# A Swin block on one core: a new order of work on all engines, an earlier fetch, a split preparation of the weights, and three PSUM banks for the last up chunks

### What is the reference?

```python
def swin_block(x, ...):
    x = x + _window_attention(_ln(x, ln1_g, ln1_b), w_qkv, pos_emb, w_out, b_out)
    h = _ln(x, ln2_g, ln2_b)
    h = gelu(h @ w_mlp1 + b_mlp1) @ w_mlp2 + b_mlp2
    return x + h

def _window_attention(x, ...):          # 49 tokens in a window, 12 heads
    x = roll(x, (-3, -3))
    q, k, v = split(x @ w_qkv)          # each cut into windows and heads
    dots = q @ k.T * 32 ** -0.5 + pos_emb[rel]      # and masks on the last windows
    return roll(softmax(dots) @ v @ w_out + b_out, (3, 3))
```

### What does the change do?

- The order of the pieces is new on TensorE, VectorE, ScalarE and GpSimd. There is one step more of running ahead.
- The load of block 1 and the identity matrix are issued ahead of the other constants; later blocks are loaded one step earlier.
- The preparation of the qkv weights is done in parts: those of q and k first, those of v after the first hT. 33 small products on the identity matrix come ahead of everything on TensorE.
- In the last block the second and third up chunks go to the banks of qk and of the scores, and don't wait for the GELU of the chunk before; the square of the third waits until one GELU is done.

```diff
-AHEAD, BEHIND = 2, 3
+AHEAD, BEHIND = 3, 3
...
+        def up_bank(b, f):
+            return (up_ps[:, 0:BTOK], qk_ps[:, 0:BTOK], s_ps[:, 0, 0:BTOK])[f if b.is_block(BLOCKS - 1) else 0]
...
+            load_block(Block(0))
+            eng.dma_start(ident[:, :], identity).then_inc(ident_loaded, 16)
+            for n in range(1, EARLY):                       # EARLY = 2
+                load_block(Block(n))
+            load_rest(eng)
             def step(s):
-                load(s + 2)
-                if (s + 2).is_block(0):
-                    load_rest(eng)
-                store(s - 3)
+                load(s + 3)
+                store(s - 2)
...
         @block.gpsimd
             def step(s):
-                rstd_2(s - 2)
-                scale_2(s - 2)
-                divide(s - 1, 1)
-                bias_x(s - 1)
-                subtract_max(s - 1, 3)
-                divide(s - 1, 2)
-                center_1(s + 1)
-                rstd_1(s + 1)
+                bias_x(s)
+                scale_1(s + 1)
+                divide(s - 1, 3)
                 if s.is_block(0):
                     fill_rest()
                 subtract_max(s, 0)
-                divide(s - 1, 3)
-                scale_1(s + 1)
+                subtract_max(s, 1)
                 divide(s, 0)
-                subtract_max(s, 1)
-                bias_x1(s - 2)
+                divide(s, 1)
+                center_2(s - 1)
+                rstd_2(s - 1)
+                scale_2(s - 1)
                 subtract_max(s, 2)
-                center_2(s - 1)
+                subtract_max(s, 3)
+                center_1(s + 2)
+                rstd_1(s + 2)
+                divide(s, 2)
+                bias_x1(s - 1)
...
         @block.scalar
             def square(b, f):
                 eng.wait_ge(up_made, b.count(CH, f + 1))
-                eng.activation(h_arg[:, up_ring(b, f)], up_ps[:, 0:BTOK], ACT.Square).then_inc(square_ready, 1)
+                if b.is_block(BLOCKS - 1) and f == 2:
+                    eng.wait_ge(gT_ready, b.count(CH, 1))
+                eng.activation(h_arg[:, up_ring(b, f)], up_bank(b, f), ACT.Square).then_inc(square_ready, 1)
...
         @block.vector
+            def split_wq_wk():
+                eng.wait_ge(qkv_loaded, 16 * QKV_LOADS)
+                gain(0)
+                gain(1)
+                bias_row(0)
+                bias_row(1)
+                lower(0)
+                lower(1)
+            def split_wv():
+                gain(2)
+                bias_row(2)
+                lower(2)
                 eng.wait_ge(zeroed, ZEROED)
...
             def step(s):
+                statistics1(s + 2)
+                add_bias(s, 0)
+                statistics2(s - 1, 0)
+                maximum(s, 0)
+                residual(s - 1, 1)
+                gelu(s - 2, 0)
+                await_statistics1(s + 2)
+                aggregate1(s + 2)
+                add_bias(s, 1)
+                maximum(s, 1)
+                softmax_sum(s, 0)
+                statistics2(s - 1, 1)
+                reciprocal(s, 0)
+                residual(s - 1, 2)
+                tanh_argument(s - 2, 1)
+                hT_lower(s + 1)
+                if (s + 1).is_block(0):
+                    split_wv()
...
         @block.tensor
+            eng.wait_ge(ident_loaded, 16)
+            for _ in range(WARM_UP):                        # WARM_UP = 33
+                eng.matmul(up_ps[0:32, 0:32], ident[0:32, 0:32], ident[0:32, 0:32], start=True, stop=True)
...
             def up_chunk(b, f):
-                if some(n := b.count(CH, f)):
+                if b.is_block(BLOCKS - 1) and f > 0:
+                    eng.wait_ge(biased, b.count(PAIRS, PAIRS))
+                elif some(n := b.count(CH, f)):
                     eng.wait_ge(gT_ready, n)
...
             def step(s):
-                scores(s - 1, 2)
-                probs_times_v(s - 2, 3)
-                qk_chunk(s, 0)
-                transpose_probs(s - 1, 0, 0)
-                up_chunk(s - 3, 2)
-                qk_chunk(s, 1)
-                transpose_probs(s - 1, 0, 1)
-                project(s - 2, 3)
-                qk_chunk(s, 2)
                 probs_times_v(s - 1, 0)
                 scores(s - 1, 3)
+                qk_chunk(s, 2)
+                project(s - 1, 0)
+                transpose_probs(s - 1, 1, 1)
+                h2T_block(s - 2)
                 qk_chunk(s, 3)
                 down_block(s - 3)
                 qk_chunk(s, 4)
-                h2T_block(s - 2)
-                transpose_probs(s - 1, 1, 0)
-                project(s - 1, 0)
+                v_pair(s, 0)
+                up_chunk(s - 2, 0)
                 qk_chunk(s, 5)
-                transpose_probs(s - 1, 1, 1)
-                v_pair(s, 0)
+                v_pair(s, 1)
+                transpose_probs(s - 1, 2, 0)
+                probs_times_v(s - 1, 1)
                 if s.is_block(0):
                     pos_and_w1_row()
                 scores(s, 0)
-                probs_times_v(s - 1, 1)
-                transpose_probs(s - 1, 2, 0)
-                v_pair(s, 1)
-                up_chunk(s - 2, 0)
+                v_pair(s, 2)
                 transpose_probs(s - 1, 2, 1)
                 project(s - 1, 1)
-                v_pair(s, 2)
                 scores(s, 1)
                 probs_times_v(s - 1, 2)
                 transpose_probs(s - 1, 3, 0)
                 v_pair(s, 3)
                 up_chunk(s - 2, 1)
+                project(s - 1, 2)
                 transpose_probs(s - 1, 3, 1)
                 hT_block(s + 1)
-                project(s - 1, 2)
+                if (s + 1).is_block(0):
+                    make_row(2)
+                scores(s, 2)
+                probs_times_v(s - 1, 3)
+                transpose_probs(s, 0, 0)
+                qk_chunk(s + 1, 0)
+                project(s - 1, 3)
+                transpose_probs(s, 0, 1)
+                up_chunk(s - 2, 2)
+                qk_chunk(s + 1, 1)
+                transpose_probs(s, 1, 0)
```

More of the change, by code:

```diff
@@ L214, in build_swin_block @@
         down_made, result_ready = sem("down_made"), sem("result_ready")
+        ROW_BANKS = (o_ps[:, 0], o_ps[:, 1], pT_ps[:, :])
         QKV_LOADS, MLP_LOADS, BIAS_LOADS, OUT_LOADS = 3, 4, WS + 2, 4
@@ L231, in load_rest @@
             for sem, dst, src in (
-                (ident_loaded, ident[:, :], identity),
                 (out_loaded, bout_sb[:, :], row(b_out).broadcast_to([ROWS, DIM])),
@@ L259, in _, with load_block @@
         def _(eng):
+            def load_block(b):
+                eng.dma_start(x_in[:, b.ring(4)].rearrange("p a n -> p (a n)"),
+                              x[b.base:b.base + 1].rearrange("a p n -> (a p) n")).then_inc(x_loaded[b.ring(4)], 16)
             @stage
             def load(b):
+                if b.base < EARLY:
+                    return
                 if some(n := (b - 4).count(PAIRS, PAIRS)):
                     eng.wait_ge(x1_ready, n)
-                eng.dma_start(x_in[:, b.ring(4)].rearrange("p a n -> p (a n)"),
-                              x[b.base:b.base + 1].rearrange("a p n -> (a p) n")).then_inc(x_loaded[b.ring(4)], 16)
+                load_block(b)
             @stage
@@ L417, in _, with upper, wv_upper @@
             load_qkv_weights(eng)
-            for c in range(3):
-                eng.wait_ge(aug_ready, c + 2)
+            def upper(c, parts):
+                eng.wait_ge(aug_ready, parts)
                 eng.activation(wqkv_hi[:, INNER * c:INNER * c + INNER], wqkv_aug[:, INNER * c:INNER * c + INNER], ACT.Copy)\
                    .then_inc(w_hi_ready, 1)
+            upper(0, 3)
+            upper(1, 4)
             eng.wait_ge(zeroed, ZEROED)
+            def wv_upper():
+                upper(2, 6)
             def w1_upper():
@@ L524, in step @@
             def step(s):
-                take_qk(s, 4)
+                take_oT(s - 2, 2)
+                take_pT(s - 2, 3, 0)
+                square(s - 3, 1)
+                take_pT(s - 2, 3, 1)
+                hT_upper(s)
+                if s.is_block(0):
+                    wv_upper()
+                exponential(s - 1, 1)
+                tanh(s - 3, 1)
+                take_oT(s - 2, 3)
+                take_pT(s - 1, 0, 0)
+                take_qk(s, 0)
+                take_pT(s - 1, 0, 1)
+                take_v(s - 1, 3)
+                square(s - 3, 2)
+                take_qk(s, 1)
+                take_pT(s - 1, 1, 0)
+                take_oT(s - 1, 0)
+                hi_apart(s)
+                tanh(s - 3, 2)
+                take_qk(s, 2)
                 if (s - 2).is_block(0):
@@ L528, in step @@
                 h2T_upper(s - 2)
-                take_pT(s - 1, 1, 0)
+                exponential(s - 1, 2)
+                take_qk(s, 3)
+                exponential(s - 1, 3)
+                lo_apart(s)
+                take_pT(s - 1, 1, 1)
+                take_qk(s, 4)
```

(86 more changed lines are left out.)

### Where does the old version spend its time?

One profiled execution on the slowest core, in us unless ns is written; L12 is line 12 of the kernel. 1 busy time (PEld: TensorE's weight loads), 2 busy tenths in 40 slices (PEclk: granted clock), 3 DMA queues, 4 the chain that ended last, 5 costly groups with the idle time before them and its releaser, 6 DMA issues.

```text
span 2688.7 us, 146911 instructions
## 1 busy us (share of the span) xinstructions
PE 2652.1 (99%) x64394; PEld 2421.7 (90%) x64394; DVE 2232.8 (83%) x6028; ACT 1946.1 (72%) x4613; POOL 2100.9 (78%) x2061
## 2 busy tenths in 40 slices
PE   7999999999999999999999999999999999999997
PEld 5899999999999999999999999999999999999996
DVE  4888888888888888888888888888888888888885
ACT  3777777777777777777777777777777777777774
POOL 4887887788788878877887887788788778878874
PEclk9999999999999999999999999999999999999998
DMA  1000000000000000000000000000000000000000
GB/s 29 18 18 17 19 19 17 17 19 19 17 20 19 17 17 19 19 17 19 19 17 17 19 19 17 19 20 17 17 19 19 17 17 22 17 17 19 19 15 11
DMA packets 31712, 49.18 MB, mean 18 GB/s; under 512 B 5555, under 2 KB 30981, under 8 KB 31077
## 3 DMA queue, kind: packets, MB, share of 16 engines
q1 hardware_dynamic: 30740, 39.34, 4.9%
q10 hardware_dynamic: 336, 0.44, 0.1%
HBM read 20.51 MB, written 19.27 MB: 15 GB/s over the span
## 4 chain that ended last, share of the span: by engine, by line
PE 98%; DVE 0%; POOL 0%; SPq 0%; ACT 0%; issue 0%; DMA 0%; DVEq 0%
PE qk_ps L830 18%; PE s_ps L928 13%; PE pT_ps L942 13%; PE o_ps L960 11%; PE up_ps L909 11%; PE v_ps L830 10%; PE o_ps L973 10%; PE up_ps L830 8%; PE qk_ps L840 2%; PE v_ps L881 2%; SPq L241 0%; DVE h_arg L736 0%; DMA x_in<-in_x 0%; ACT h_arg L516 0%; SPq L253 0%
## 5 line engine op out<-in xcount | busy, mean ns | idle before, releaser
L388 POOL TENSOR_TENSOR probs<-s_sb,s_rec 113x588 f32<-113x588 f32 x512 | 601.5, 1175 | 271.1 <-DVE s_rec L683 264.1
L381 POOL TENSOR_TENSOR s_sb<-s_sb,s_max 113x588 f32<-113x588 f32 x512 | 601.0, 1174 | 257.3 <-DVE s_max L670 238.7
L662 DVE TENSOR_TENSOR s_sb<-s_ps,bias_sb 113x588 f32<-113x588 f32 x512 | 389.3, 760 | 212.4 <-PE s_ps L928 212.2
L497 ACT ACTIVATE pT<-pT_ps 113x294 f32<-113x294 f32 x1024 | 428.9, 419 | 161.0 <-PE pT_ps L942 160.5
L942 PE MATMUL pT_ps<-ident,probs 113*113 113x113 f32 x3072 | 497.1, 270 | 1.5 <-POOL probs L388 1.5
L942 PEld LDWEIGHTS pT_ps<-ident,probs 113*113 113x113 f32 x3072 | 433.6, 178 | 22.3 <-POOL probs L388 2.0
L928 PEld LDWEIGHTS s_ps<-k_sb,q_sb 32*49 32x49 f32 x24576 | 329.1, 121 | 85.0 <-issue 33.4
L670 DVE TENSOR_REDUCE s_max<-s_sb 113x12 f32<-113x588 f32 x512 | 388.1, 758 | 8.8
L928 PE MATMUL s_ps<-k_sb,q_sb 32*49 32x49 f32 x24576 | 393.3, 207 | 0.0
L676 DVE TENSOR_REDUCE s_sum<-s_sb 113x12 f32<-113x588 f32 x512 | 379.8, 742 | 9.8 <-ACT s_sb L488 6.8
L472 ACT ACTIVATE q_sb<-qk_ps 128x392 f32<-128x392 f32 x384 | 191.0, 497 | 270.6 <-PE qk_ps L830 255.1
(11 more groups left out here) (78 smaller groups left out, 5566.1 us busy)
## 6 DMA issues: line engine op xcount, KB each, us to landing
x_in<-in_x SPq DMA_DIRECT2D x128, 147.0 KB
out<-x SPq DMA_DIRECT2D x128, 147.0 KB
wqkv_raw<-in_w_qkv ACTq DMA_DIRECT2D x1, 432.0 KB, 4.8
w_raw<-in_w_mlp SPq DMA_DIRECT2D x2, 144.0 KB
bias_sb<-in_mask SPq DMA_DIRECT2D x1, 173.0 KB
wout_sb<-in_w_out SPq DMA_DIRECT2D x1, 144.0 KB
pos_sb<-in_pos_emb SPq DMA_DIRECT2D x7, 1.3 KB
ident<-in_identity SPq DMA_DIRECT2D x1, 64.0 KB, 2.4
```

The lines of the kernel that those rows point to most:

```text
L381: eng.tensor_tensor(at, at, s_max[:, p].unsqueeze(2).broadcast_to([SPAN, HEADS, TOK]), ALU.subtract).then_inc(shifted, 1)
L388: eng.tensor_tensor(probs[:, p].rearrange("q h w j -> q (h w) j")[:, :, 0:TOK], s_sb[:, p].rearrange("q b c (w j) -> q (b c w) j", w=2), s ...
L497: eng.activation(pT[:, p % 2, CH * half:CH * half + CH].rearrange("q c h i -> q (c h) i"), pT_ps[0:SPAN, 0:CH * 128].rearrange("q (c i) -> ...
L662: eng.tensor_tensor(s_sb[:, p], s_ps[0:SPAN, :, 0:CH * ROWS].rearrange("q b (c m) -> q b c m", c=CH), bias_of(b, p).unsqueeze(1).unsqueeze ...
```

### What were the times without the change?

| | |
|---|---|
| measured, median | 2696.31 us |
| profiled execution, its own time | 2690.55 us |
| its span | 2688.7 us |
| busy: PE, PEld, DVE, ACT, POOL | 2652.1, 2421.7, 2232.8, 1946.1, 2100.9 us |
| chain that ended last, by engine | PE 98% |
| softmax of one pair, mean of one: L662 bias (DVE) | 760 ns |
| L670 maximum (DVE) | 758 ns |
| L381 subtraction (POOL) | 1174 ns |
| L488 exponential (ACT) | 682 ns |
| L676 sum (DVE) | 742 ns |
| L388 division (POOL) | 1175 ns |

### Did it help?

Faster: a run takes 1.5% less time than it did.

The changed kernel takes 2655.77 us, the median of four runs (2650.91 to 2657.11), against 2696.3 us (2696.19 to 2696.88): a ratio of 0.9846, 95% interval 0.9829 to 0.9863, so 40.5 us or 1.5% faster. The forecast was 2671 us.

What follows compares the result with a forecast made beforehand. The prediction took TensorE to bound the middle, 20.47 us a block with hardly a gap. From 2696 us it took 13 (middle), 7 (fill) and 5 (drain), giving 2671 us, between 2632 and 2704 us.

Steps and rivals of the forecast that it cites:

- the middle: TensorE's steady blocks: the change only permutes pieces; their new sum is about 20.35 us, 0.1 us less per block, 13 us in all.
- The fill: Start of the kernel: earlier fetch and split-off value weights start first qk 5 us sooner, v pairs fill gaps; 7 us.
- the drain: Last block: three banks let up products run without waiting for GELU, about 4 us, plus 1 us for h2T.
- Neighbours: TensorE's middle: a three-pass product's first pass costs 0.26 us after another kind, 0.18 us after its like; six like neighbours, not three.
- The feared softmax wait: Pair 0, scores to probs transposition, only about 7.5 us: 0.4 us more wait per block, about 2735 us; slower overall 0.20.

### Why was the prediction right in the outcome and wrong in the middle of the kernel?

**Faster, as forecast, but 40.5 us rather than 25 us.** The fill and the drain were forecast at 12 us together and gave 10 us. The middle was forecast at 13 us and gave 29.5 us. With the new order alone, everything else put back, the middle gave 15.8 us; that this is near the 13 us is luck, since it is made of removed waits and a new pause, and the forecast had neither.

**The main cause is waits of TensorE in the middle that the new order no longer meets: one for a GELU, 0.115 us of the 0.236 us by which a block became shorter, is shown by a run, and a second, for ScalarE, is read from rows.** The prediction held that TensorE goes from piece to piece with hardly a gap and that only the kind of the neighbours matters. That step failed. The first wait stands in the timeline of the kernel before:

```profile
1009.74 0.85 DVE L613 TENSOR_SCALAR var<-mv 98x4 f32<-98x4 f32 x2
1010.51 0.55 DVE L747 SCALAR_TENSOR_TENSOR gT<-h_arg,up_ps 128x392 f32<-128x392 f32 x1
...
1010.91 0.34 PE L830 MATMUL qk_ps<-hT_hi,wqkv_hi 97*128 97x392 f32 x1
...
1011.11 2.15 PEld L909 LDWEIGHTS up_ps<-w_sb,gT 128*98 128x98 f32 x24 [0.19 <-DVE gT L747]
1011.12 2.32 PE L909 MATMUL up_ps<-w_sb,gT 128*98 128x96 f32 x24
```

The last GELU of a block sat in VectorE's list behind the two additions to the variance and ended at 1011.06 us; the down block could load its first weights only then, so that this load was not hidden under the pass before. The weight loads of the down block stood 30.8 us in all for the GELU in the kernel before and 5.0 us in the changed one, as their rows on the two pages say; the row of before is

```profile
L909 PEld LDWEIGHTS up_ps<-w_sb,gT 128*98 128x98 f32 x3072 | 279.3, 168 | 31.0 <-DVE gT L747 30.8
```

Moving that one GELU ahead of the two additions in the kernel before, and nothing else, took the period from 20.483 to 20.368 us and the time from 2694.46 to 2676.72 us (ratio 0.9936, 0.9919 to 0.9952). On TensorE only the last pass ahead of the down block and the down block itself became shorter. That shows the 0.115 us.

The second wait is read from rows and was not tried by itself. The qk chunks share one bank, and in the old order the third came 1.37 us behind the second, no more than the round trip through ScalarE takes. Timeline of the kernel before:

```profile
1007.05 0.35 PE L830 MATMUL qk_ps<-hT_lo,wqkv_hi 97*128 97x392 f32 x1
...
1007.83 0.53 ACT L475 ACTIVATE k_sb<-qk_ps 128x392 f32<-128x392 f32 x1
1007.88 0.68 PE L973 MATMUL o_ps<-wout_sb,oT 128*98 128x96 f32 x6
...
1008.41 0.19 PEld L830 LDWEIGHTS qk_ps<-hT_lo,wqkv_hi 97*128 97x128 f32 x1
1008.42 0.45 PE L830 MATMUL qk_ps<-hT_lo,wqkv_hi 97*128 97x392 f32 x1
```

ScalarE is done at 1008.36 us and the weight load starts at 1008.41 us. In each of 119 blocks compared it starts 0.05 us behind the end of ScalarE's reading; in the changed kernel no qk chunk comes closer than 0.18 us. The projection ahead counts 0.54 us here, and 0.46 us where a v pair follows it, so about 0.07 us of a block is this wait. In the new order the qk chunks stand 1.68 us or more apart. Some 0.05 us of a block are left for which no cause was found; the kinds of the neighbours may have a part in them.

**Neighbours: the count was wrong.** A first pass of 0.26 us behind another kind of piece, 0.18 us behind its like, was taken for a cost of switching, 0.1 us in a block. Putting a transposition between two three-pass products of the changed kernel, one switch more, left the period at 20.24 us and the time at 2654.07 us (the changed kernel: 2655.77 us): the piece ahead is booked 0.08 us shorter in that case. Intervals between starts must be summed over both pieces. Not every switch is free: moving one probs-times-v away from the scores beside it, so that a block has five runs of small products in place of four, lengthened the stretch of the moved pieces by 0.22 us with no wait in it. But the old and the new order both have four such runs.

**A term that was not in the sum: a pause of TensorE that no wait explains.** With the new order alone the kernel took 2679.11 us, and in nearly half of the blocks TensorE paused 0.11 to 0.52 us behind the eleventh weight load of one run of 48. Leaving only the 33 small products at the start out of the changed kernel brought the same pause back at the same weight load, a mean period of 20.354 us, and 2665.77 us. So the products, which the prediction gave no value, are worth 10 to 13 us (2665.77 against 2655.77 us, or the ratios 0.9893 and 0.9846), and not in the fill, where TensorE's first product of real work came at 7.21 us with them and at 6.69 us without. The only lasting trace of them that was found is that they moved all later instructions of TensorE back by their number.

**The fill: right mechanism, smaller size.** The first qk product came 4.6 us sooner (5 us forecast), but the lead at block 2 was 4.4 us, not 7 us: it was 7.1 us at the third scores and was partly given back in a wait of 2.33 us for the first probs.

**The drain: right.** Three banks shortened the stretch from the first up chunk of the last block to its down block from 10.52 to 6.38 us, and alone in the kernel before they gave 5.1 us (ratio 0.9981, 0.9971 to 0.9990). The rest of the drain gave 1.6 us, where 1 us was forecast.

**The feared softmax wait did not come.** The transposition of the probs of pair 0 starts 7.56 us behind its scores (1001.11 to 1008.67 us), as computed, and TensorE waits for probs 2.3 us in the whole run by its row on the page, 2.33 us of it the one wait in the fill. The 2735 us named for it hold only if the middle's 13 us are lost as well: 0.4 us in each of 128 blocks are 51 us, which on 2671 us would give 2722 us.

### What carries over to other kernels?

Where TensorE is busy 99% and still has something to give, read the idle time of its weight loads with the engine that ended it: 30.8 us of waiting for one GELU stood on a line of the page, and one moved line on VectorE was worth 17.7 us of 2694 us by the medians, 14.4 us in the middle by the traces. Not every such wait costs; whether it does is seen in the interval from the last product of the piece ahead to the first product of the piece behind, summed over both pieces and compared with another place where the same two kinds meet. When pieces are moved on one engine, look whether the engines that keep their own order now stand for something that comes later: a move of two pieces on TensorE that looked harmless cost 75 us, 0.38 of its 0.605 us a block in such waits.

### What was not expected of the hardware?

TensorE can pause 0.11 to 0.52 us in the middle of a run of small products with no wait in it, and whether it did depended here on how many instructions came before: with 66 matrix products and 66 weight loads more at the very start, 56 disturbed blocks of 120 became none. A reading that fits, but that no run here isolates, is the fetching of instructions. In the trace a block of TensorE is 503 weight loads, 503 products and 18 semaphore waits, exactly 1024 instructions, in the kernel before and after alike. The page counts, in both kernels, the same packets of the kind instruction on one queue:

```profile
q8 instruction: 512, 8.39, 1.3%
```

That is 8.39 MB / 512 = 16.4 KB a packet and four packets for each of the 128 blocks, so 256 instructions for each packet if these are TensorE's. The Trainium skill, "Runtime: NRT & Kernel Launch", Instruction fetch mechanics, says that an engine's instructions are refilled in blocks of 16 KiB, 256 instructions, and that crossing into the next block is mostly hidden. Both sizes agree with the trace. With 1024 instructions a block, such a crossing comes at the same four places in every block, and a second, rarer pause fits this: in the kernel with the new order alone, five blocks have one of 0.15 to 0.18 us behind the nineteenth weight load of probs-times-v of pair 3, which is 126 loads, 126 products and 4 waits, so 256 instructions, behind the first. Timeline of the weight loads of that kernel:

```profile
1204.98 0.22 PEld L976 LDWEIGHTS o_ps<-pT,v_sb 49*32 49x32 f32 x19
1205.37 0.26 PEld L976 LDWEIGHTS o_ps<-pT,v_sb 49*32 49x32 f32 x29 [0.17 <-issue]
```

As to the hiding, if these pauses are such crossings, it fails at these two places and holds at the other two of the same kernel and at all four of the changed kernel. Why these places, and why only about half of the blocks are hit, stays open.
